# Mask, scale and row maximum of two single-head attentions in one VectorE instruction

### What does this kernel compute?

```
def _L0_xattn_ref(query, key, value, Wq, bq, Wk, bk, Wv, bv):
    q = query @ Wq + bq;  k = key @ Wk + bk;  v = value @ Wv + bv
    weights = softmax(einsum('bqh,bkh->bqk', q, k), axis=-1)
    return einsum('bqk,bkh->bqh', weights, v)
def _L1_xattn_ref(...):                        # layer norms first
    scores = einsum('bqe,bke->bqk', q, k) * E ** -0.5
    return einsum('bqk,bke->bqe', softmax(scores), v) @ Wo + bo
x = x + tanh(g_xattn[L]) * xattn_L(layernorm(x), ctx)
x = x + tanh(g_ffn[L]) * ffn_L(layernorm(x))
```

### Which lines change?

One VectorE instruction, tensor_tensor_reduce, takes the place of the scalar_tensor_tensor and the tensor_reduce. It writes (scores + mask) * (-scale), the negated rows, and their minimum, which is the negated row maximum. ScalarE multiplies by -1 in its exponential. The score matmul of the next tile waits on the semaphore of that one instruction (centered); the semaphore top_ready is no more counted up in these attentions, so the multi-head attentions wait for its count from a lower base.

```diff
+LEAST = 3.0e38
...
                 if i is not None:
                     dve.wait_ge(scored, A.base + i.t + 1)
                     free_again(dve, p_turned, A.base, i, 2)
-                    dve.scalar_tensor_tensor(prob[:, i.par, 0:P], ps[:, 0, 0:P], A.scale, seq_mask, ALU.mult, ALU.add).then_inc(top_ready, 1)
+                    dve.tensor_tensor_reduce(prob[:, i.par, 0:P], ps[:, 0, 0:P], seq_mask, -A.scale, LEAST, ALU.add, ALU.min,
+                                             top[:, i.par, 0:1]).then_inc(centered, 1)
                 if o is not None:
                     dve.wait_ge(exped, A.base + o.t + 1)
                     dve.reciprocal(rinv[:, o.par, 0:1], rsum[:, o.par, 0:1]).then_inc(sum_inverted, 1)
-                if i is not None:
-                    dve.wait_ge(top_ready, A.base + i.t + 1)
-                    dve.tensor_reduce(top[:, i.par, 0:1], prob[:, i.par, 0:P], AX.X, ALU.max, negate=True).then_inc(centered, 1)
...
-                    dve.wait_ge(top_ready, A.base + i.t + 1)
+                    dve.wait_ge(top_ready, A.mbase + i.t + 1)
...
-                    act.activation(prob[:, r, 0:P], prob[:, r, 0:P], ACT.Exp, bias=top[:, r, 0:1],
+                    act.activation(prob[:, r, 0:P], prob[:, r, 0:P], ACT.Exp, bias=top[:, r, 0:1], scale=-1.0,
                                    accum_out=rsum[:, r, 0:1]).then_inc(exped, 1)
...
-                    free_again(pe, top_ready, A.base, i, 1)
+                    free_again(pe, centered, A.base, i, 1)
```

### Where does the old version spend its time?

The page is one execution under the profiler, slowest core; times in us unless marked ns, Lnnn a source line. Parts: engine busy times, 40 slices in busy tenths (PEclk is TensorE's granted clock), DMA queues, the critical chain, the costliest instruction groups (busy, mean ns, idle before and its releaser), DMA issues.

```text
span 750.1 us, 18735 instructions
## 1 busy us (share of the span) xinstructions
PE 578.9 (77%) x5775; PEld 480.3 (64%) x5775; DVE 541.9 (72%) x2104; ACT 394.2 (53%) x1004; POOL 293.4 (39%) x345
## 2 busy tenths in 40 slices
PE   0882664886799999869998464997999847899980
PEld 0761222774689989736666354996566646899980
DVE  4798896788977777857888663777698885456670
ACT  0574782883344444336665043784666623667750
POOL 4802361000000000044562557666777526764442
PEclk9995695997799999958999657999899985899995
DMA  6027005000000000000000122452400022232323
GB/s 176 23 50 299 2 2 178 9 2 8 8 18 18 21 21 14 0 1 2 3 3 2 38 78 74 124 174 80 133 2 3 3 75 66 68 85 66 123 61 98
DMA packets 48112, 41.52 MB, mean 55 GB/s; under 512 B 12414, under 2 KB 42652, under 8 KB 47772
## 3 DMA queue, kind: packets, MB, share of 16 engines
q1 hardware_dynamic: 43420, 30.79, 14.3%
q0 software_dynamic: 4608, 9.68, 3.8%
HBM read 24.19 MB, written 16.24 MB: 54 GB/s over the span
## 4 chain that ended last, share of the span: by engine, by line
PE 54%; DVE 20%; issue 6%; POOL 5%; ACT 4%; DMA 2%; SPq 0%; POOLq 0%; DVEq 0%; ACTq 0%
PE ps L1764 11%; PE ps L1169 8%; PE ps L1774 5%; PE ps L769 4%; POOL expert_rows L1844 3%; PE ps L779 2%; PE ps L792 2%; PE ps L1188 2%; PE ps L1186 2%; PE ps L1187 2%; PE ps L817 2%; PE ps L785 2%; DVE hs_col L938 1%; DVE space L933 1%; PE ps L1745 1%
## 5 line engine op out<-in xcount | busy, mean ns | idle before, releaser
L1764 PE MATMUL ps<-space,xT 128*128 128x128 f32 (+1 forms) x800 | 107.7, 284 | 0.0
L629 POOL TENSOR_SCALAR xn<-x,moments,rstd 128x128 f32<-128x128 f32 x32 | 25.4, 796 | 209.5 <-DVE rstd L620 207.9
L1764 PEld LDWEIGHTS ps<-space,xT 128*128 128x128 f32 (+1 forms) x800 | 100.2, 196 | 0.1
L1326 DVE SCALAR_TENSOR_TENSOR x<-ps,ew,x 128x128 f32<-128x128 f32 x272 | 76.4, 344 | 28.2 <-PE ps L1169 25.0
L1844 POOL DMA_INDIRECT expert_rows<-sent,slot x64 | 62.1, 971 | 62.0 <-DVE slot L1565 43.7
L1611 DVE TENSOR_TENSOR space<-sg,ps 128x256 f32<-128x256 f32 x120 | 41.4, 372 | 52.9 <-PE ps L1774 44.7
L1169 PE MATMUL ps<-w_dn,space 128*128 128x128 f32 x544 | 73.0, 282 | 4.6 <-DVE space L1342 4.5
L1857 POOL DMA_INDIRECT expert_results<-space,b_to x62 | 59.4, 957 | 42.1 <-DVE b_to L1606 28.2
L1169 PEld LDWEIGHTS ps<-w_dn,space 128*128 128x128 f32 x544 | 69.0, 193 | 10.2 <-DVE space L1342 5.4
L1221 ACT ACTIVATE space<-ps 128x512 f32<-128x512 f32 x64 | 38.3, 598 | 58.3 <-PE ps L1188 57.9
L1694 ACT COPY xT<-w_block 128x512 f32 (+1 forms) x80 | 55.9, 698 | 16.0 <-issue 11.8
(11 more groups left out here) (308 smaller groups left out, 1485.7 us busy)
## 6 DMA issues: line engine op xcount, KB each, us to landing
expert_rows<-w_block SPq DMA_DIRECT2D x2, 2700.0 KB, 11.5
space<-expert_rows SPq DMA_DIRECT2D x80, 67.5 KB
x_split<-expert_results SPq DMA_DIRECT2D x16, 256.0 KB, 3.7
w_block<-in_L_ffn_w_dram SPq DMA_DIRECT2D x2, 1024.0 KB, 6.7
space<-in_L_ffn_w_dram SPq DMA_DIRECT2D x32, 64.0 KB, 1.9
space<-in_L_ffn_W_dram SPq DMA_DIRECT2D x32, 64.0 KB, 2.1
space<-in_L_ffn_W_dram SPq DMA_DIRECT2D x8, 176.0 KB, 2.5
w_block<-in_L_ffn_w_dram SPq DMA_DIRECT2D x2, 512.0 KB, 8.6
```

The costliest lines, as they stand in the source:

```text
L1326: last = dve.scalar_tensor_tensor(x[:, t, :], ps[:, BANK_Y[g % 2], P * j:P * j + P], ew[:, t, bass.ds(n.n, 1)], x[:, t, :], ALU.mult, ALU.add)
L1764: last = pe.matmul(ps[0:size, bank[s % 2], P * c:P * c + P], b_w[:, s % 2, W * k + off:W * k + off + size], b_xT[:, s % 2, :], start=True, ...
```

### What were the times without the change?

| | before |
|---|---|
| time, median of 3 | 756.75 us (752.46 to 760.10) |
| span of the profiled execution | 750.1 us |
| VectorE busy over the span | 541.9 us (72%) |
| TensorE matmul busy over the span | 578.9 us (77%) |
| ScalarE busy over the span | 394.2 us (53%) |
| attention L = 0, 40 to 56 us: VectorE busy | 14.96 of 16 us |
| attention L = 1, 140 to 164 us: VectorE, ScalarE, TensorE busy | 20.79, 20.85, 21.09 of 24 us |

### What happened to the run time?

Run time went down by 0.69%.

The changed kernel takes 750.82 us (median of 10 runs, 746.17 to 752.03) against 756.18 us (10 runs, 752.46 to 760.10): a ratio of 0.9931, 95% interval 0.9907 to 0.9955, that is 5.4 us less (3.4 to 7.0).

The account below looks back on a forecast made before the run. VectorE was taken to bound L = 0, a VectorE-ScalarE-TensorE loop L = 1; about 1 us saved to 1 lost plus 2.4 to 3.5 us saved summed to about 2.5 us, giving 754.3 us, range 748.5 to 760.5.

Parts of the forecast that it names:

- L = 0 was to lie between a saving and a loss of 1 us: Single-head attention L = 0, VectorE-bound: L491 to L501 becomes 0.45 to 0.57 us against 0.52, over 16 steps.
- the latency from the reciprocal to the instruction that reads it: L = 0, VectorE: without L497 to hide it, L501 waits for the reciprocal's 0.15 us and a semaphore, some 0.25 us.
- L = 1 runs in a loop through VectorE, ScalarE and TensorE, and gains 2.4 to 3.5 us: Single-head attention L = 1: 0.60 us from L491 to L497's end becomes 0.28 to 0.45, saving 0.15 to 0.32 a step.
- capped at 0.22 us a step: L = 1: saving limited to ScalarE's 0.22 us idle time a step, as its own work then fills the step.
- The estimate of the fused instruction: VectorE, both single-head attentions: main part as long as L491, 0.28 us, with a slot of 0.20 us.
- The forecast rival: Fused instruction 0.3 us slower: L = 0 loses about 5 us, L = 1 about 2, 764 us; slower by over 1%: 0.10.
- An output of the minimum might take an instruction of its own: VectorE, fused instruction: writing the minimum costs up to the reciprocal's slot of 0.12 us if it is a separate instruction.

### Why was the prediction right, and too small?

The main cause: the fused instruction takes a dependent instruction out of the chain that paces each attention, and the chain is another one in each. In L = 1, the larger part, a loop runs from VectorE's scores' instruction to ScalarE's exponential, over TensorE, and back to VectorE. Before, the row maximum had to wait until the masked scores were written; one instruction now gives both, and the exponential starts 0.33 us after the scores' instruction instead of 0.63. In L = 0 VectorE's own instructions pace the step: from the scores' instruction to the scaling of the row sum of the tile ahead they take 0.40 us instead of 0.52. The stretches of one steady step, read from the starts in the timelines (us), close both sums; the last two columns are the changed kernel with a row maximum that nothing reads, behind the reciprocal or ahead of the fused instruction:

| | before | changed | idle one behind | idle one ahead |
|---|---|---|---|---|
| L = 1: scores' instruction to exponential | 0.63 | 0.33 | 0.33 | 0.33 |
| L = 1: exponential to next scores' instruction | 1.91 | 1.91 | 1.91 | 2.10 |
| L = 0: scores' instruction to scaling of the row sum | 0.52 | 0.40 | 0.47 | 0.41 |
| L = 0: that scaling to next scores' instruction | 1.58 | 1.58 | 1.56 | 1.77 |
| L = 0: exponential to next scores' instruction | 1.46 | 1.65 | 1.71 | 1.85 |

In L = 1 all of the gain lies in the way to the exponential and none elsewhere. TensorE's next score matmul, which now waits for the second output too, starts 0.44 us after the scores' instruction (149.60 to 150.04) against 0.42 before (152.45 to 152.87), so that this wait is not the gain. In L = 0 the exponential comes 0.31 us earlier as well, but a step gains only VectorE's 0.12 us, and the other 0.19 us go into a longer time from the exponential to the next scores' instruction: it doesn't pace those steps. With the idle row maximum behind the reciprocal the kernel still took 750.03 us; with the same instruction ahead of the fused one it took 756.05 us, nearly the time of the kernel before (756.22 us). So the number of VectorE's instructions is not what decides, but whether one stands in the chain. In L = 0 an instruction ahead also stands in VectorE's own chain, so that run can't tell there whether the later exponential costs anything; the last row of the table can.

The prediction said 754.3 us with a range of 748.5 to 760.5 and 0.80 for a change within 1%. Measured were 750.82 us and -0.7%. The direction and the range held; the saving was forecast at 2.5 us and is 5.4 us (5.5 us by the ends of the attentions). The forecast's own terms, nothing for L = 0 and 2.4 to 3.5 us for L = 1, have their middle at 2.95 us, so 2.5 us was put a little low even by them.

- *L = 0 was to lie between a saving and a loss of 1 us.* This is the term that was mis-sized: L = 0 ends 2.2 us earlier. That VectorE's instructions bound its step was right. The stretch from the scores' instruction to the scaling of the row sum was put at 0.45 to 0.57 us against 0.52 and is 0.40 us. The prediction took 0.25 us for the latency from the reciprocal to the instruction that reads it, of which only 0.15 us stood in a row (0.19 us measured), and up to 0.12 us for an instruction that writes the minimum; such an instruction is there, of 84 ns, but the next one starts at the same time. And it took one steady step for the whole stage. While the pipeline filled, the old masked scores lasted up to 0.46 us and the row maximum waited for them, so that this stretch was up to 0.72 us long; before and after, at the fourth tile:

```profile
32.62 0.46 DVE L491 SCALAR_TENSOR_TENSOR prob<-ps,const 128x128 f32<-128x128 f32 x1
33.34 0.20 DVE L501 TENSOR_SCALAR rgate<-rinv,gates 128x1 f32<-128x1 f32 x1
```
```profile
32.53 0.28 DVE L492 CUSTOM_DVE_ANT_0 prob<-ps,const 128x128 f32<-128x128 f32 x1
32.93 0.21 DVE L500 TENSOR_SCALAR rgate<-rinv,gates 128x1 f32<-128x1 f32 x1
```

  Filling, draining and the last tile gave 0.65, 0.55 and 0.47 us beside the 0.60 us of the five steady steps between. In the changed kernel the chain of waits runs over VectorE alone from 28.02 to 50.34 us; only in the draining steps and the last tile does it go through the exponential, which starts 0.30 us sooner after the last scores' instruction than before.
- *L = 1 runs in a loop through VectorE, ScalarE and TensorE, and gains 2.4 to 3.5 us.* The loop is right; that the size is too, 3.3 us, is luck in part. With the fused instruction in L = 1 alone its end moved by 3.8 us, with the one in L = 0 alone by nothing beyond what L = 0 had gained. But the 4.0 us gained from the third tile to the end lie above the range, and 0.75 us lost ahead of it bring the sum back into it. The gain was capped at 0.22 us a step, ScalarE's idle time, and is 0.31 us (2.54 to 2.23). Idle time is counted from the end of the instruction before, while neighbours overlap: after the change the exponential starts 0.17 us after the start of a copy that lasts 0.26 us, where before it started 0.48 us after it:

```profile
152.60 0.26 ACT L653 COPY oT<-ps 128x128 f32<-128x128 f32 x1
```

  This is the copy in the kernel before (timeline); the exponential behind it started at 153.08 us. The slack was 0.31 us from start to start and 0.22 us by idle time. Nor were the full 2.54 us the step of all 16 tiles: nine steps shrank from 22.89 to 20.27 us together and the last four from 8.37 to 7.57, the last tile gained 0.62 us, and the start and the filling lost 0.75 us (sum 3.29).
- *The estimate of the fused instruction, 0.28 us for the main part, was right:* its median is 284 ns. The forecast rival, that it runs its 128 columns slower than the plain ones, did not come about.
- *An output of the minimum might take an instruction of its own.* It does. The Trainium skill says so on the page "VectorE: DVE Perf Modes", section "Two Vector instructions with no wait between them": an operation that also writes out its accumulator is two instructions, the main one and an accumulator read. The trace agrees, with 32 of each.

What stays open is the time from the end of L = 0 to the third scores' instruction of L = 1. It takes 79.70, 79.92 and 80.00 us in the three profiles with the old instructions in L = 0, and 80.08 to 80.45 us in the four with the fused one, so some of the lead of L = 0 is lost there. Whether that comes with the change or from one execution to the next, seven profiles don't show. With the fused instruction in L = 0 alone the gain was 2.25 us at its own end and 1.85 us at the end of L = 1, and with the 3.82 us of L = 1 alone that comes to 5.7 us against 5.5 us with both. With the idle row maximum ahead, L = 1 still ends 1.5 us before its end in the first profile of the kernel before, and it stays open why the time of 756.05 us shows nothing of that. Whether a smaller latency would shorten the step of L = 1 below 2.23 us was not tried; ScalarE's copy and exponential now follow one another at 0.17 us.

### What carries over to other kernels?

Ask of a merged instruction first which dependent chain it shortens, across engines or on one, and only then how many slots it frees: the same idle instruction cost 0 to 0.05 us a step behind the result, where its engine waited anyway, and about 0.20 us ahead of it. To see whether an engine's result paces a step, compare the time from it to the next step's start before and after: where that stretch grows by what the result gained, it doesn't. Take the slack of an engine from start to start of its instructions, since idle time counted from an end hides the overlap, and cost the filling and the draining steps of a short pipeline by their own rows: here they and the last tile were most of what L = 0 gained. When single executions differ by as much as the change is worth, compare medians or marks within the trace, and not two spans.

### What did the runs show of the hardware?

- Two VectorE instructions that do not depend on one another start 0.20 us apart at a duration of 0.28 us; one that reads the other's result through a semaphore starts about 0.32 us after it (L491 at 39.03 us, L497 at 39.35). The reciprocal between them took 0.12 us to the next start there; with an instruction behind it that waits for nothing, it took 0.07 (44.57 to 44.64).
- The read of the accumulator starts with the next instruction (both at 38.64 us), and ScalarE's exponential starts 0.03 us after the read's end (152.13 to 152.16 us): the second output of the fused instruction is there 0.30 us after its start.
- The mean granted clock of TensorE differs from one execution of a kernel to the next, 0.855 to 0.878 over 54 executions of the kernel before, and an execution is about 4.2 us shorter for each 0.01 more: that moves a single time by more than the change does.
